# The head weights' four loads issued by ScalarE instead of SyncE, in a cross-attention kernel on eight cores

## The chip, the cores and the metric

The kernel runs on all 8 cores of one Trainium2 chip. Each core computes its own 16 of 128 sequences; the weights go to every core, and no core waits for another. The metric is device time in microseconds of the slowest core, as a median over runs. Before the change it is 142.11 us (3 runs, 141.76 to 142.37).

## What is computed

Two layers. The first is an attention block with 16 heads of 64, whose queries come from `x` and whose keys and values come from `ctx`, with a feed-forward part behind it; the second a single-head cross attention and a self attention. Cut to what matters for the loads:

```python
qn, kn, vn = ln(q, ...), ln(k, ...), ln(v, ...)          # tokens, 128 wide
qh = einsum('btd,hed->bhte', qn, Wq)                     # 16 heads of 64
kh = einsum('btd,hed->bhte', kn, Wk)
vh = einsum('btd,hed->bhte', vn, Wv)
attn = (einsum('bhte,bhse->bhts', qh, kh) + rel_bias[idx]) / 8
out = einsum('bhts,bhse->bhte', softmax(attn), vh)       # then @ fc_w.T + fc_b
x = q + attn_out;  x = x + gelu(ln(x) @ W1.T + b1) @ W2.T + b2
# second layer: cross attention to ctx, a small gelu MLP, self attention, sum
```

## The kernel before

The 1024 tokens of a core are worked on in 4 groups of 256 (two tiles of 128 tokens), numbered 0 to 3. Every engine has one hand-written list of steps, in an order fixed in the code; engines meet only at semaphores. The names used here:

- `xcs` holds the tokens, x and context side by side (256 KB a group). `kq_s` (a view of `hid`) holds the head weights of keys and queries, in four chunks c of two head pairs each; a chunk is 256 KB, 256 contiguous rows of 1 KB in memory. `vf_s` holds the weights of values and output, in two loads of 512 KB (rows of 2 KB). `cols` (43 KB) holds gains, shifts and the relative bias, a row for each partition; `rows` and `ffn` are 512 KB each (rows of 4 KB).
- SyncE (lines 552 to 567) issues all loads but `cols`, in one queue: context 0, head weights 0, x 0, head weights 1 to 3, tokens 1, value weights 0 and 1, tokens 2, rows, tokens 3, ffn, and two tiny ones. ScalarE issues `cols` (line 950) as its first step; then come the table load for Exp (line 943), the scaling of the bias (line 964, waits for cols), and the copies of the head weights.
- TensorE: warm-up products (593), then `transpose_heads` (line 608) for chunks 0, 1 and 2, the transposes of context 0 (648), chunk 3, the transposes of x 0 (639), ten products without use that keep it busy (599), a projection (656), the first value weights (620), transposes of x 1, the second value weights, and then the keys (670 to 672). From there it goes on with keys, scores (704), values (687), probabilities (715), attention (725), feed-forward (746, 755) and the second layer.
- ScalarE copies each transposed chunk to `w_hi` (954), VectorE forms `w_lo` (1157). VectorE's list begins: statistics of context 0 (1195), the bound of the values (1145 to 1152, waits for cols), aggregation of context 0 (1201), statistics of x 0, and so on, with the low halves of the chunks between. GpSimd raises the variances to -1/2 (1467), after it scaled two columns of cols (1446).
- Semaphores: `x_loaded[g]` and `ctx_loaded[g]` are one and the same for g of 1 to 3, and two for g = 0; `kq_loaded[c]`, `cols_loaded`, `vf_loaded[q]` one for each load.

Of the kernel before, what the change touches and what calls it, by code (L numbers as in the profile page):

```python
# [24 lines left out]
HC = HP // HQ  # L25
# [5 lines left out]
G = NSEQ * SEQ // GT  # L31
# [79 lines left out]
def slots(u):  # L111

    t, n = UNITS[u]
    return slice(t, t + n)
# [17 lines left out]
def xattn_kernel(nc, xc, heads_kq, heads_vf, cols_in, rows_in, ffn_in, fc1b_in, fc2_in, out):  # L132
    with ExitStack() as ctx:
        def sb(name, shape, dt=F32):
            return ctx.enter_context(nc.sbuf_tensor(name, shape, dt))

        def sem(name):
            return ctx.enter_context(nc.semaphore(name))
# [31 lines left out]
        xcs = sb("xcs", [P, G, 2, NJ, D])  # L170
# [65 lines left out]
        kq_s = stage[:, 0:2 * HP * D].rearrange("p (q a h d) -> p q a h d", q=2, a=2, d=D)  # L236
# [5 lines left out]


        x_loaded = [sem(f"x_loaded{g}") for g in range(G)]
        ctx_loaded = [x_loaded[g] if g else sem("ctx_loaded0") for g in range(G)]
        kq_loaded = [sem(f"kq_loaded{c}") for c in range(HQ)]
        cols_loaded = sem("cols_loaded")
        vf_loaded = [sem(f"vf_loaded{q}") for q in range(2)]
# [67 lines left out]
        def by_weight(tile):  # L316
            return tile.rearrange("p (a h e) -> p a h e", a=2, e=P)
# [99 lines left out]
        def to_read(engine, place):  # L417

            b, before = place
            engine.wait_ge(filled[b], before + 1)  # L420
            return bank[b]
# [101 lines left out]
        def x_epsilon(add, g):  # L523
            add(z_rs[:, g, 0], z_mv[:, g, 0, :, 1], x_steps[g], 4)
# [13 lines left out]
        @block.sync  # L538
        def _(sp):
            def load_xc(g):  # L540
                sp.dma_start(xcs[:, g], xc[g]).then_inc(x_loaded[g], 16)

            def load_kq(c):
                q, at = c // 2, c % 2 * HC
                sp.dma_start(kq_s[:, q, :, at:at + HC], heads_kq[q].rearrange("a p h d -> p a h d")[:, :, at:at + HC])\
                    .then_inc(kq_loaded[c], 16)

            def load_vf(q):
                heads = slice(q * HP // 2, (q + 1) * HP // 2)
                sp.dma_start(vf_s[:, :, heads], heads_vf.rearrange("a p h d -> p a h d")[:, :, heads]).then_inc(vf_loaded[q], 16)  # L550

            sp.dma_start(xcs[:, 0, 1], xc[0][:, 1]).then_inc(ctx_loaded[0], 16)
            load_kq(0)
            sp.dma_start(xcs[:, 0, 0], xc[0][:, 0]).then_inc(x_loaded[0], 16)
            load_kq(1)
            load_kq(2)
            load_kq(3)
            load_xc(1)
            load_vf(0)
            load_vf(1)  # L560
            load_xc(2)
            sp.dma_start(rows[:], rows_in[:, 0:R_VB]).then_inc(rows_loaded, 16)
            load_xc(3)
            sp.dma_start(ffn[:], ffn_in).then_inc(ffn_loaded, 16)
            sp.wait_ge(zeros_set, 3)
            sp.dma_start(fc2t[0:H1 + 1, :], fc2_in).then_inc(small_loaded, 16)
            sp.dma_start(fc1b[:], fc1b_in).then_inc(small_loaded, 16)

            def store(u):
                t, n = UNITS[u]  # L570
                sp.wait_ge(out_ready[u], n)
                sp.dma_start(out[t // NJ, :, t % NJ:t % NJ + n], ot[:, slots(u)]).then_inc(out_stored, 16)

            store(0); store(1); store(3); store(2)
            sp.wait_ge(out_stored, 16 * NU)

        @block.tensor
        def _(pe):
# [206 lines left out]
            def cross_scores(u, freed):  # L785
                g, _, span = of_group(u)
                to, done = place(CROSS_AT[u], freed)
                pe.wait_ge(act_steps[u], 2)
                if u in RAW:
                    pe.wait_ge(*xkc_out(g))  # L790
                    small_scores(u, to, fT[:, all_tokens(u)], xkc[:, RAW_GROUPS.index(g), span]).then_inc(done, 1)
                else:
                    small_scores(u, to, fT[:, all_tokens(u)], xk[:, g, span]).then_inc(done, 1)
# [138 lines left out]
        def _(act):  # L932
# [8 lines left out]
            def exp_table():  # L941

                nc.scalar.preload_act_table(ACT.Exp)
# [5 lines left out]
            def load_cols():  # L949
                act.dma_start(cols[:], cols_in).then_inc(cols_loaded, 16)  # L950

            def heads_high_half(c):
                from_ = to_read(act, HEADS_AT[c])
                activation(w_hi[:, c], by_weight(from_), ACT.Copy).then_inc(qk_steps[c], 1)
# [7 lines left out]
            def scale_bias():  # L962
                act.wait_ge(cols_loaded, 16)
                activation(relb, relb, ACT.Copy, scale=SCALE0).then_inc(bias_scaled, 1)

            def queries_in(g):
                act.wait_ge(cols_loaded, 16)
                from_ = to_read(act, X_AT[g])
                if g >= 2:
                    act.wait_ge(qn_steps[g - 2], 3)  # L970
                activation(qn32[:, g % 2, :], from_[:, 0:GT], ACT.Identity, bias=col(QB), scale=col(QG)).then_inc(qn_steps[g], 1)
                activation(qn_hi[:, g, :], from_[:, 0:GT], ACT.Identity, bias=col(QB), scale=col(QG)).then_inc(qn_steps[g], 1)

            def keys_in(g):
                act.wait_ge(cols_loaded, 16)
                from_ = to_read(act, CTX_AT[g])
                if g >= 2:
                    act.wait_ge(kn_steps[g - 2], 3)
                activation(kn32[:, g % 2, :], from_[:, 0:GT], ACT.Identity, bias=col(KB), scale=col(KG)).then_inc(kn_steps[g], 1)
                activation(kn_hi[:, g, :], from_[:, 0:GT], ACT.Identity, bias=col(KB), scale=col(KG)).then_inc(kn_steps[g], 1)  # L980

            def context_in(g):
                act.wait_ge(cols_loaded, 16)
                from_ = to_read(act, CTX_AT[g])
                activation(xk[:, g, :], from_[:, 0:GT], ACT.Identity, bias=col(XB), scale=col(XG)).then_inc(xk_ready[g], 1)
# [9 lines left out]
            def xf_copy(g):  # L995
                from_ = to_read(act, XF_AT[g])
                act.wait_ge(zeros_set, 2)
                activation(xf[:, g, :, 0:H1], from_[:, 0:NJ * H1].rearrange("p (j h) -> p j h", h=H1), ACT.Copy).then_inc(xf_ready[g], 1)
# [107 lines left out]
            def c_in(u):  # L1106
                from_ = to_read(act, CN_AT[u])
                activation(cT[:, all_tokens(u)], from_[:, tokens(u)], ACT.Identity, bias=col(CB), scale=col(CG))\
                    .then_inc(act_steps[u], 1)

            load_cols(); exp_table(); scale_bias(); heads_high_half(0); heads_high_half(1); heads_high_half(2)
            keys_in(0); heads_high_half(3); context_in(0); x_epsilon(add_epsilon, 1); queries_in(0); xf_copy(0)
            values_in(0); ctx_epsilon(add_epsilon, 1); queries_in(1); keys_out(0, 0); x_epsilon(add_epsilon, 2)
            keys_in(1); keys_out(0, 3); context_in(1); values_in(1); keys_out(0, 6); keys_out(0, 7)
# [411 lines left out]
def build_program(shapes):  # L1526
    nc = bass.Bass("TRN2", target_bir_lowering=False)
    args = [nc.dram_tensor(f"in_{name}", shape, F32, kind="ExternalInput").ap() for name, shape in shapes.items()]
    args.append(nc.dram_tensor("out", (G, P, NJ, D), F32, kind="ExternalOutput").ap())
    xattn_kernel(nc, *args)  # L1530
    return nc
# [15 lines left out]
```

## Time and profile before

| | |
|---|---|
| median of 3 runs | 142.11 us (141.76 to 142.37) |
| the profiled execution | 143.46 us |
| its span (first to last instruction), slowest core | 141.9 us (cores 139.4 to 141.9) |
| busy, slowest core | TensorE 130.1 us (92%), VectorE 114.3 (81%), ScalarE 86.9 (61%), GpSimd 64.7 (46%) |
| read from memory | 4.24 MB, nearly all in the first 20 us |

Times in the rows are microseconds from the start of the span. PE is TensorE's products, PEld its weight loads, DVE VectorE, ACT ScalarE, POOL GpSimd, SPq and ACTq the queues of SyncE and ScalarE, whose times are those of issue. L608 is line 608 of the kernel. A line that begins with a start and a duration may merge several instructions (x4). What stands in brackets is the idle time of that engine just before, and what ended it.

### The profile page before, as it was taken

What the parts mean: (1) busy time and instruction counts of PE and PEld (TensorE: products, weight loads), DVE (VectorE), ACT (ScalarE), POOL (GpSimd) and SP (SyncE); (2) the same over time, 40 slices, a digit from 0 to 9 for tenths busy, and PEclk for the clock granted to TensorE, in tenths of its full rate; (3) what the DMA queues carried; (4) which work ended last, traced back from release to release, by engine and by line L of the source; (5) the groups of instructions that cost most, each with busy time, mean ns of one, the idle gap of its engine ahead of it and who ended that gap; (6) DMA issues with size and microseconds to landing.
All of it is one profiled execution on the core that took longest, in us unless ns stands there. A gap on an engine that the chain in (4) does not pass through costs nothing.

```text
span 141.9 us, 4978 instructions; the slowest of 8 cores (139.4 to 141.9 us)
## 1 busy us (share of the span) xinstructions
PE 130.1 (92%) x1665; PEld 113.2 (80%) x1665; DVE 114.3 (81%) x302; ACT 86.9 (61%) x178; POOL 64.7 (46%) x81
## 2 busy tenths in 40 slices
PE   5819999997999999899999999999999999979990
PEld 5718999996766889796899976899889788768770
DVE  5437899898899999899999999956815578877972
ACT  3206868898266556924373028996599857785950
POOL 2811489997172002450500385698952121644630
PEclk9985799999999999999999999999999999999999
DMA  2599940000000000000000000000000000010003
GB/s 84 102 266 307 288 152 6 2 0 5 5 0 5 2 0 5 5 0 2 5 0 7 5 0 5 0 5 0 0 5 2 0 2 0 5 37 2 5 0 111
DMA packets 3913, 5.07 MB, mean 36 GB/s; under 512 B 429, under 2 KB 2738, under 8 KB 3890
## 3 DMA queue, kind: packets, MB, share of 16 engines
q1 hardware_dynamic: 3746, 4.72, 11.5%
q8 instruction: 14, 0.23, 0.7%
q14 instruction: 9, 0.07, 0.2%
q10 hardware_dynamic: 144, 0.04, 0.1%
HBM read 4.24 MB, written 0.52 MB: 34 GB/s over the span
## 4 chain that ended last, share of the span: by engine, by line
PE 84%; DMA 5%; issue 3%; DVE 3%; SPq 1%; ACT 1%; DVEq 0%; ACTq 0%
PE banks L687 15%; PE banks L725 11%; PE banks L704 7%; PE banks L670 6%; PE banks L671 5%; PE banks L715 5%; PE banks L672 5%; PE banks L746 5%; DMA hid<-in_heads_kq 5%; PE banks L755 5%; PE banks L599 3%; PE banks L608 2%; PE banks L854 2%; PE banks L620 2%; PE banks L863 1%
## 5 line engine op out<-in xcount | busy, mean ns | idle before, releaser
L429 POOL TENSOR_TENSOR prob<-prob,b_mx 128x1024 f32<-128x1024 f32 x7 | 13.4, 1908 | 19.5 <-DVE b_mx L1267 19.4
L1015 ACT ACTIVATE vbuf<-banks 128x512 f32<-128x512 f32 x15 | 8.8, 595 | 16.4 <-PE banks L687 16.2
L1007 ACT ACTIVATE kbuf<-banks 128x512 f32<-128x512 f32 x18 | 10.8, 598 | 7.6 <-PE banks L672 6.9
L725 PE MATMUL banks<-vbuf,probT 128*64 128x128 f32 x256 | 15.3, 274 | 0.1
L725 PEld LDWEIGHTS banks<-vbuf,probT 128*64 128x64 f32 x256 | 14.1, 137 | 1.0 <-issue 0.7
L687 PE MATMUL banks<-vfc_hi,vn_hi 128*64 128x512 f16 x64 | 13.2, 379 | 0.0
L687 PE MATMUL banks<-vfc_lo,vn_hi 128*64 128x512 f16 x64 | 13.2, 379 | 0.0
L687 PE MATMUL banks<-vfc_hi,vn_lo 128*64 128x512 f16 x64 | 13.2, 379 | 0.0
L1260 DVE SCALAR_TENSOR_TENSOR prob<-banks,cols 128x512 f32<-128x512 f32 x16 | 10.6, 684 | 1.9 <-PE banks L704 1.9
L1245 DVE COPY vbuf<-banks 128x512 f32<-128x512 f32 x17 | 11.1, 676 | 0.3 <-PE banks L687 0.3
L704 PE MATMUL banks<-kbuf 64*64 64x64 f32 x512 | 9.9, 222 | 1.3 <-issue 1.3
L704 PEld LDWEIGHTS banks<-kbuf 64*64 64x64 f32 x512 | 8.7, 134 | 2.6 <-issue 2.0
L1019 ACT ACTIVATE prob<-prob 128x1024 f32<-128x1024 f32 x8 | 8.5, 1062 | 3.2 <-POOL prob L429 3.0
L1467 POOL TENSOR_TENSOR c_rs<-c_rs,neg_half 128x2 f32<-128x2 f32 x4 | 3.9, 979 | 13.7 <-DVE c_rs L1206 11.3
L670 PE MATMUL banks<-qn_hi,w_lo 128*128 128x256 f32 x32 | 9.8, 307 | 0.0
L1267 DVE TENSOR_REDUCE b_mx<-prob 128x16 f32<-128x1024 f32 x8 | 9.7, 1209 | 0.0
L1271 DVE TENSOR_REDUCE b_sum<-prob 128x16 f32<-128x1024 f32 x8 | 9.6, 1206 | 0.0
L1237 DVE COPY kbuf<-banks 128x512 f32<-128x512 f32 x14 | 9.3, 676 | 0.3 <-PE banks L672 0.3
L1467 POOL TENSOR_TENSOR z_rs<-z_rs,neg_half 128x2 f32<-128x2 f32 x8 | 5.6, 702 | 8.5 <-ACT z_rs L939 4.9
L671 PE MATMUL banks<-kn_lo,w_hi 128*128 128x256 f32 x32 | 9.1, 283 | 0.0
L670 PE MATMUL banks<-kn_hi,w_lo 128*128 128x256 f32 x32 | 9.0, 283 | 0.0
L672 PE MATMUL banks<-kn_hi,w_hi 128*128 128x256 f32 x32 | 9.0, 283 | 0.0
(186 smaller groups left out, 381.1 us busy)
## 6 DMA issues: line engine op xcount, KB each, us to landing
hid<-in_heads_kq SPq DMA_DIRECT2D x4, 256.0 KB, 7.8
hid<-in_heads_vf SPq DMA_DIRECT2D x2, 512.0 KB, 9.8
xcs<-in_xc SPq DMA_DIRECT2D x3, 256.0 KB, 10.2
rows<-in_rows SPq DMA_DIRECT2D x1, 512.0 KB, 11.8
ffn<-in_ffn SPq DMA_DIRECT2D x1, 512.0 KB, 13.2
out<-hid SPq DMA_DIRECT2D x4, 128.0 KB, 2.1
xcs<-in_xc SPq DMA_DIRECT2D x2, 128.0 KB, 5.2
cols<-in_cols ACTq DMA_DIRECT2D x1, 43.0 KB, 3.3
```

Source lines behind the costliest of these rows:

```text
L429: engine.tensor_tensor(prob[:, t % PROBS], prob[:, t % PROBS], b_mx[:, t, :].unsqueeze(2).to_broadcast((P, H, SEQ)), ALU.subtract).then_in ...
L670: mm(dst, low, hi[:, g, :], start=True, stop=False)
L671: mm(dst, high, lo[:, g, :], start=False, stop=False)
L672: last = mm(dst, high, hi[:, g, :], start=False, stop=True)
L687: last = mm(half(to, par), left[:, g, at:at + SEQ], right[:, n * HP // 2:(n + 1) * HP // 2, par, :], start=(k == 0), stop=(k == 2))
L704: last = mm(half(bank[b], seq)[:, hp * SEQ:(hp + 1) * SEQ], half(kbuf, head)[:, g % 2, hp, 1, at:at + SEQ], half(kbuf, head)[:, g % 2, hp, ...
L725: last = mm(half(to, par)[:, 0:D], probT[:, t % 2, hp, par * SEQ:(par + 1) * SEQ], vbuf[:, (2 * t + par) % VRING, hp, :], start=(hp == 0), ...
L1007: activation(kbuf[:, g % 2, hp], from_.rearrange("p (a t) -> p a t", a=2), ACT.Copy).then_inc(k_evac_act, 1)
L1245: nc.vector.tensor_copy(vbuf[:, s % VRING, n * HP // 2:(n + 1) * HP // 2, :], by_head(from_)).then_inc(v_evac_dve, 1)
L1260: nc.vector.scalar_tensor_tensor(out=prob[:, t % PROBS].rearrange("p (k a) s -> p k a s", a=2)[:, :, head], in0=from_.rearrange("p (k s) - ...
L1267: nc.vector.tensor_reduce(b_mx[:, t, :], prob[:, t % PROBS], AX_X, ALU.max).then_inc(soft_steps[t], 1)
L1271: nc.vector.tensor_reduce(b_sum[:, t, :], prob[:, t % PROBS], AX_X, ALU.add).then_inc(soft_steps[t], 1)
```

## The change

The four loads of head weights leave SyncE's list and are issued by ScalarE, the first ahead of cols, three behind it, all ahead of the table load. SyncE loads tokens 0 in one piece, x and context together, as it does for the other groups, and the extra semaphore for context 0 goes away. What is loaded, where to, and who waits for which chunk stay as they were.

```diff
-        ctx_loaded = [x_loaded[g] if g else sem("ctx_loaded0") for g in range(G)]
+        ctx_loaded = x_loaded
...
-            def load_kq(c):
-                q, at = c // 2, c % 2 * HC
-                sp.dma_start(kq_s[:, q, :, at:at + HC], heads_kq[q].rearrange("a p h d -> p a h d")[:, :, at:at + HC])\
-                    .then_inc(kq_loaded[c], 16)
...
-            sp.dma_start(xcs[:, 0, 1], xc[0][:, 1]).then_inc(ctx_loaded[0], 16)
-            load_kq(0)
-            sp.dma_start(xcs[:, 0, 0], xc[0][:, 0]).then_inc(x_loaded[0], 16)
-            load_kq(1)
-            load_kq(2)
-            load_kq(3)
+            load_xc(0)
             load_xc(1)
             load_vf(0)
...
+            def load_kq(c):
+                q, at = c // 2, c % 2 * HC
+                act.dma_start(kq_s[:, q, :, at:at + HC], heads_kq[q].rearrange("a p h d -> p a h d")[:, :, at:at + HC])\
+                    .then_inc(kq_loaded[c], 16)
...
-            load_cols(); exp_table(); scale_bias(); heads_high_half(0); heads_high_half(1); heads_high_half(2)
+            load_kq(0); load_cols(); load_kq(1); load_kq(2); load_kq(3); exp_table(); scale_bias(); heads_high_half(0); heads_high_half(1); heads_high_half(2)
```

## Rows read from the trace of the kernel before

**Rows 1.** Spans of the cores, with the mean granted clock of TensorE.
```profile
core 1: 141.9 us, clock 0.976
...
core 3: 141.3 us, clock 0.996
```
**Rows 2.** The chain that ended last, in order of time: start, duration, what.
```profile
2.47 7.38 DMA hid<-in_heads_kq
```
**Rows 3.** Timeline of core 1, TensorE, 10 to 19 us: start, duration, instruction.
```profile
10.09 1.09 PE L608 MATMUL banks<-ident,hid 128*128 128x128 f32 x4 [3.68 <-DMA hid<-in_heads_kq]
...
12.72 1.06 PE L608 MATMUL banks<-ident,hid 128*128 128x128 f32 x4
...
13.58 0.63 PE L639 MATMUL banks<-ident,xn 128*128 128x128 f32 x2
...
19.09 0.38 PE L670 MATMUL banks<-qn_hi,w_lo 128*128 128x256 f32 x1
```
**Rows 4.** Waits of TensorE from 19 us on: total, times, longest.
```profile
PE banks L704 <- issue: 1.3, 2, 0.7
```
**Rows 5.** Timeline of core 1, issues of loads: start, time of issue.
```profile
1.06 0.40 SPq L552 DMA_DIRECT2D xcs<-in_xc  x1
1.06 0.40 ACTq L950 DMA_DIRECT2D cols<-in_cols  x1
...
2.47 1.45 SPq L545 DMA_DIRECT2D hid<-in_heads_kq  x3
...
4.47 2.42 SPq L550 DMA_DIRECT2D hid<-in_heads_vf  x2
```
**Rows 6.** DMA queues of the page: packets, MB, share of 16 engines.
```profile
q1 hardware_dynamic: 3746, 4.72, 11.5%
...
q10 hardware_dynamic: 144, 0.04, 0.1%
```
**Rows 7.** Windows of core 1, the last columns TensorE's clock, DMA share, GB/s.
```profile
0.00:10.00 10.00, 4.94 (x24) 4.73 (x24) 4.12 (x18) 2.14 (x3) 4.46 (x15) 0.96 0.56 137
...
0.00:14.00 14.00, 8.61 (x40) 8.06 (x41) 7.33 (x27) 4.13 (x8) 5.15 (x16) 0.83 0.70 189
...
0.00:17.00 17.00, 11.61 (x62) 11.04 (x64) 10.21 (x38) 6.54 (x14) 6.54 (x18) 0.80 0.74 205
...
0.00:20.00 20.00, 14.61 (x95) 13.64 (x96) 12.57 (x43) 8.67 (x18) 8.24 (x21) 0.83 0.73 210
4.00:6.00 2.00, 2.00 (x12) 2.00 (x11) 1.34 (x9) 0.26 (x1) 1.83 (x4) 1.00 0.19 56
10.00:18.00 8.00, 7.67 (x48) 7.03 (x48) 6.45 (x23) 5.40 (x13) 2.21 (x3) 0.62 1.00 304
```
**Rows 8.** Issues of the page and of the timeline: the load of rows.
```profile
rows<-in_rows SPq DMA_DIRECT2D x1, 512.0 KB, 11.8
...
7.88 0.76 SPq L562 DMA_DIRECT2D rows<-in_rows  x1
```
**Rows 9.** Timeline of core 1: first readers of context 0, cols and x 0.
```profile
1.50 1.28 ACT L943 ACT_TABLE_LOAD   x1 [1.50 <-PEq L1527]
...
4.27 0.48 DVE L1195 BATCH_NORM_STATS2 z_st<-xcs 128x6 f32<-128x128 f32 x2 [0.79 <-DMA xcs<-in_xc]
4.44 0.26 ACT L964 ACTIVATE cols<-cols 128x64 f32<-128x64 f32 x1 [1.66 <-DMA cols<-in_cols]
...
6.37 0.71 POOL L1467 TENSOR_TENSOR z_rs<-z_rs,neg_half 128x2 f32<-128x2 f32 x1 [0.28 <-DVE z_rs L1206]
...
9.31 0.49 DVE L1195 BATCH_NORM_STATS2 z_st<-xcs 128x6 f32<-128x128 f32 x2 [3.09 <-DMA xcs<-in_xc]
```
**Rows 10.** Timeline of core 3, TensorE: chunks 0 and 3, first keys.
```profile
8.53 1.09 PE L608 MATMUL banks<-ident,hid 128*128 128x128 f32 x4 [2.59 <-DMA hid<-in_heads_kq]
...
12.26 1.06 PE L608 MATMUL banks<-ident,hid 128*128 128x128 f32 x4
...
18.59 0.39 PE L670 MATMUL banks<-qn_hi,w_lo 128*128 128x256 f32 x1
```

## The prediction

> **What bounds the kernel now.** I read the spans of the cores first: core 1 is the slowest, 141.9 us, at a mean granted clock of 0.976, and core 3 is 0.6 us behind it at 0.996 [rows 1]. Then the chain that ended last, from its start: after the first issues it is one transfer of the head weights, 7.38 us long, that ends at 9.85 us, and from there it is TensorE nearly without a break [rows 2]. TensorE's timeline shows what hangs on that transfer: it sat idle 3.68 us until the second chunk of head weights was in and started on it at 10.09; the fourth chunk follows at 12.72, the transposes of x at 13.58, and the first product of keys (line 670) at 19.09 [rows 3]. From there on the longest waits of TensorE for one thing are 1.3 us, in two pieces [rows 4]. So the kernel has a head of 19 us that is set by loads, and a body of 123 us that is set by TensorE's own work. Whatever moves the first product of keys moves the end by as much; whatever only reaches other engines' work in the head moves nothing.
>
> **What the head waits for.** SyncE issues in the order tokens of context 0, head weights 0, tokens x 0, head weights 1 to 3, tokens 1, value weights (two), tokens 2 and so on, 0.4 to 0.5 us each, until the second value load, where the pair takes 2.42 us because the queue is full [rows 5]. All that is in one queue, so a chunk of head weights waits for nothing but what stands ahead of it: for chunk 1 that is 128 + 256 + 128 KB, its own 256 KB and the 43 KB of cols, 811 KB or 0.83 MB. The page shows the grain of the work: 3746 packets on q1 and 144 on q10, which is the queue of ScalarE [rows 6]. That is one packet for each contiguous row: cols is 128 rows plus 16 closing packets, and the head weights (2 x 128 rows a chunk) have rows of 1 KB, tokens and value weights of 2 KB, rows and ffn of 4 KB.
>
> **How fast bytes come.** Running totals from the windows of core 1: 137 GB/s x 10 us = 1.37 MB by 10 us, 2.65 MB by 14, 3.49 MB by 17, 4.20 MB by 20; between 4 and 6 us nearly nothing moves (56 GB/s), and from 10 to 18 it is 304 GB/s, the engines busy all the time [rows 7]. Chunk 1 landed at 9.85, when 1.35 MB had come, though 0.83 MB would do: the last of 16 engines lags, and instructions are fetched too, together 0.52 MB. The load of rows checks that: 3371 KB = 3.45 MB had to come, it landed at 7.88 + 11.8 = 19.7 us [rows 8], at 4.14 MB, a lag of 0.69 MB. I use 0.52 MB.
>
> **The change part by part.** Five edits.
> (1) Four issues leave SyncE's queue (three of them take 1.45 us [rows 5]), and two halves of tokens 0 become one load, 0.4 us less. SyncE's later loads are issued some 2 us earlier. Nothing is computed sooner by it: the engines are busy moving bytes anyway. Its price is that these bytes are in line earlier, beside the head weights.
> (2) ScalarE issues five loads instead of one, at 0.4 to 0.5 us each, so from 1.06 to about 3.4 us; behind them stand the table load (1.28 us, at 1.50 us before), the scaling of the bias and the first copy of head weights. Table done at about 4.7 us; the first work after it was at 4.44 us, and waited for cols [rows 9]. Cost on the path: 0, covered by the wait for cols and chunk 0. Were both there at once, it would be 0.3 us.
> (3) Context 0 comes with x 0, as one load of 256 KB. Before, context 0 was in at 4.27 us and x 0 at 9.31 us [rows 9]; the pair comes near the latter or sooner. The vector work on context (0.5 us of statistics and 0.3 us of aggregation) then stands ahead of that on x. Hidden, see (5).
> (4) The four chunks of head weights are now in a queue of their own, and the bytes of the other queue are served beside them instead of behind them. This is the term of the sum. Before, chunk 3 needed 128 + 256 + 128 + 768 + 43 = 1323 KB. How two queues share is not shown by the trace of a single large one. The nearest rows: cols on ScalarE's queue and context 0 on SyncE's were issued in the same instant, have 128 rows each, but 43 against 128 KB, and their first readers start at 4.44 and 4.27 us [rows 5, 9]; as many packets, as long a time. I take it so that the queues take turns packet by packet. Then, when chunk 3 is through (256 + 128 + 3 x 256 = 1152 packets), 1152 packets of SyncE's queue are through too: tokens 0, tokens 1, both value loads, tokens 2, rows, tokens 3 (128 + 128 + 256 + 256 + 128 + 128 + 128), which is 2560 KB. With 1067 KB of its own that is 3627 KB = 3.71 MB, and with the lag 4.23 MB: 20.0 us. Two queues may fill the hole at 4 to 6 us: (304 - 56) GB/s x 2 us = 0.50 MB, worth 1.6 us at 304 GB/s. So chunk 3 lands between 18.4 and 20.0 us; I take 18.6, as most of the hole should go when there are two queues with work. TensorE started on it at 12.72. Delay: 5.9 us.
> (5) By the same count chunk 0 comes at 9.7 us, cols (behind chunk 0 in its queue) at about 11, chunk 1 at 13.1, chunk 2 at 15.7. VectorE waits for cols before the aggregation of context 0 and with that before all of x 0, GpSimd before its powers, ScalarE before its first copy. From cols (4.44) to the power of context 0 it was 2.6 us; from the start of x's statistics (9.31) to the transposes of x (13.58) 4.3 us [rows 3, 9]; so x is ready at about 11 + 1.3 + 0.5 + 4.3 = 17.1 us, under the cover of chunk 3 by 1.5 us. Without the cover this would be the path. That a late chunk 0 alone costs nothing, core 3 shows: there TensorE began it at 8.53 us, and still had chunk 3 at 12.26, before core 1 [rows 10].
>
> **Between chunk 3 and the keys.** The end of chunk 3's transposes to the first keys is 19.09 - 13.78 = 5.31 us on core 1, where the granted clock was 0.62 on the mean of 10 to 18 us, so for much of it at the lower level of 1.2 GHz; it is 18.59 - 13.32 = 5.27 us on core 3, which kept the 2.4 GHz nearly throughout (0.996) [rows 1, 3, 7, 10]. What sets it is a chain over ScalarE's copy, GpSimd's power, VectorE's normalisation of x 1 and the last products of the value weights, all behind chunk 3 on their engines; it moves as a block. So the clock costs nothing here; only if it is still low when the keys begin, up to 1 us more.
>
> **Sum.** Span 141.9 + 5.9 = 147.8 us; the profiled execution took 143.46 us, 1.35 over the median 142.11; it would be 149.4, and the median 148.0 us.
>
> A sentence of the Trainium skill belongs here ("DMA: Bandwidth & Descriptors", Queues, rings and completion order): each engine goes round the queues that have work, but drains a whole packet of some 9 to 17 descriptors before it changes. A chunk of head weights has 256 rows over 16 engines, 16 each, so by that rule whole loads would alternate; what the profile calls a packet is a single row by my count above. This is the rival B.
>
> **The rivals.**
> A, forecast: turns by packet, 147 to 150 us. For it: cols and context 0. Chance 0.42.
> B: turns by whole load. Ahead of chunk 3 stand its own 1067 KB and tokens 0, tokens 1, value weights (two), tokens 2, 1792 KB: 2.93 + 0.52 = 3.45 MB, 16.9 us; 4.2 us late: 146.3 us, or 145.2 with the hole filled. Chance 0.22.
> C: equal bytes. 2134 KB = 2.19 + 0.52 = 2.71 MB, 14.2 us: 1.5 us late, 143.6 us. Against it: cols with a third of the bytes would have been in well before context 0. Chance 0.12.
> D, faster: the hole at 4 to 6 us comes from one queue starving the engines, and the small queue of head weights gets ahead of the long one. Chunk 3 then needs little beyond 1067 KB instead of 1323 and has 0.5 MB of the hole: up to 2.4 us earlier; but the value weights and tokens come behind it and TensorE's transposes of the four chunks take 1.1 us each, so 1.5 us is left: 140.6 us. It decides if ScalarE's queue gets over three quarters of the bytes until 10 us. For it: the hole itself. Against it: twelve loads on the other queue. Chance 0.14.
> E: no change, 142.1 us: the engines, the bytes and their total are the same, and the end of the loads at 20 us doesn't move; only issue time is saved. Chance 0.10. The Trainium skill says it so ("DMA: Bandwidth & Descriptors", Issuing engines are not separate DMA queues): several issuing engines only save the time of issue. The trace agrees in the total (busy engines from 10 to 18 us [rows 7]), but not in the order, on which the head depends.
>
> **How the numbers follow.** Slower: A, B, C; faster: D; within 0.5% (0.7 us, what a measurement of this kernel can tell): most of E and a rest of C. Chances: faster 0.14, same 0.10, slower 0.76. Range 143.0 to 150.0 us: it leaves out D, E and the tail of A. A alone: 147 to 150.
>
> **What would show it.** In the changed profile TensorE's fourth group of line 608 starts at 17.5 to 20 us (A), at 16 to 17 (B), at 14 (C), before 12.7 (D); the first reader of cols at about 11 us; the first line 670 as much later as the fourth group; from there to the end as many us as before, 122.8. Wrong it would be if the fourth group doesn't move, or if the body gets longer or shorter by over 1 us.

## The result, and the profile after

The changed kernel takes 151.26 us (4 runs, 150.63 to 152.31), against 142.24 us for the kernel before on the same chips: ratio 1.062, 95% interval 1.057 to 1.067. It is 9.0 us slower. The forecast was slower, 148.0 us with a range of 143 to 150; the time lies 1.3 us above the range. In some executions the cores of one die run at a lower clock; ratios leave such executions out, and where a trace is of one (e8) the other die is read.

The spans of the cores after, beside [rows 1]; core 4 is the slowest now, and seven of the eight have a mean clock of 0.95 or less, where the lowest was 0.970 before.

```profile
core 0: 148.4 us, clock 0.942
core 1: 146.8 us, clock 0.947
core 2: 148.2 us, clock 0.935
core 3: 149.1 us, clock 0.927
core 4: 149.1 us, clock 0.993
```

The chain that ended last, after (start, duration, what). It is [rows 2] again, a transfer of head weights, but the one of chunk 3, and 15.80 us long instead of 7.38; behind it stand the ten products without use (line 589 now) and the value weights (610) with about twice the time that they took before.

```profile
3.06 15.80 DMA hid<-in_heads_kq
18.87 0.24 issue
19.11 1.08 PE banks L598 x4
20.20 0.43 PE banks L629 x2
20.62 2.07 PE banks L589 x10
22.69 0.65 PE banks L646 x4
23.34 2.01 PE banks L610 x16
25.35 0.62 PE banks L629 x2
25.97 1.87 PE banks L610 x16
27.84 0.32 PE banks L660
```

The waits of core 4 after, 0 to 20 us (total, times, longest): TensorE waits 9.5 us for head weights, and three engines wait for cols, which nothing but ScalarE waited for before.

```profile
PE banks L598 <- DMA hid<-in_heads_kq: 9.5, 4, 6.0
...
ACT cols L959 <- DMA cols<-in_cols: 3.2, 1, 3.2
DVE v_bound L1140 <- DMA cols<-in_cols: 3.1, 1, 3.1
POOL cols L1441 <- DMA cols<-in_cols: 2.9, 1, 2.9
```

The queues of the page after (packets, MB, share), beside [rows 6]: 1232 of the packets and 1.09 MB now run on q10, ScalarE's queue.

```profile
q1 hardware_dynamic: 2514, 3.67, 8.4%
q10 hardware_dynamic: 1232, 1.09, 2.9%
```

After the keys have begun no new wait appears: TensorE's largest one from 27 us on is 1.0 us in two pieces. From the first keys to the end it is 149.1 - 27.8 = 121.3 us on the slowest core, against 141.9 - 19.1 = 122.8 us; on the median core it is 121.4 against 122.5 us. The body is 1.1 to 1.5 us shorter, not longer, for a reason that was not found (in the kernels below it is 121.3 to 122.4 us). So all of the loss is in the head. Read on every core, as a median of eight, the stations are these; they are used for all kernels below:

| | before | after |
|---|---|---|
| first transposes of chunk 0 start | 5.9 us | 6.7 us |
| first use of cols on VectorE | 4.4 | 8.1 |
| transposes of chunk 3 start (lowest, highest core) | 11.9 (11.4, 12.7) | 18.8 (17.9, 19.3) |
| from their end to the first keys | 5.3 | 7.4 |
| first keys | 18.1 | 27.0 |

The first keys are about 9 us later: 6.9 us by chunk 3 and 2.1 us by what comes between chunk 3 and the keys. The kernel's 9.0 us are not the same 9. In the two profiled executions the slowest core is 7.2 us longer (141.9 and 149.1) and the median core 7.9 us (140.5 and 148.3), since the shorter body takes some back. The medians of the runs are 9.0 us apart because the profiled execution before was 1.2 us above its median and the one after 0.6 us below.

### The profile page after: what moved, and what is told of

The parts are those of the page before. It is cut to its first block, busy times and chain, and to the rows that moved or that the text cites. A ratio compares the mean times of both kernels' runs of the same rounds, so it can differ in the third digit from the quotient of the medians.

```text
span 149.1 us, 4977 instructions; the slowest of 8 cores (146.8 to 149.1 us)
## 1 busy us (share of the span) xinstructions
PE 132.8 (89%) x1665; PEld 116.7 (78%) x1665; DVE 114.6 (77%) x302; ACT 87.1 (58%) x178; POOL 64.5 (43%) x81
## 3 DMA queue, kind: packets, MB, share of 16 engines
q1 hardware_dynamic: 2514, 3.67, 8.4%
q10 hardware_dynamic: 1232, 1.09, 2.9%
## 4 chain that ended last, share of the span: by engine, by line
PE 79%; DMA 11%; DVE 3%; issue 2%; ACTq 1%; ACT 1%; DVEq 0%
PE banks L677 14%; DMA hid<-in_heads_kq 11%; PE banks L715 10%; PE banks L694 6%; PE banks L660 6%; PE banks L736 5%; PE banks L661 5%; PE banks L705 5%; PE banks L662 5%; PE banks L745 5%; PE banks L589 3%; PE banks L610 3%; PE banks L844 2%; PE banks L646 1%; PE banks L862 1%
## 5 line engine op out<-in xcount | busy, mean ns | idle before, releaser
L677 PE MATMUL banks<-vfc_hi,vn_lo 128*64 128x512 f16 x64 | 13.8, 379 | 0.0
L677 PE MATMUL banks<-vfc_lo,vn_hi 128*64 128x512 f16 x64 | 13.8, 379 | 0.0
L677 PE MATMUL banks<-vfc_hi,vn_hi 128*64 128x512 f16 x64 | 13.7, 379 | 0.0
L598 PE MATMUL banks<-ident,hid 128*128 128x128 f32 x16 | 4.3, 427 | 9.5 <-DMA hid<-in_heads_kq 9.5
L1462 POOL TENSOR_TENSOR z_rs<-z_rs,neg_half 128x2 f32<-128x2 f32 x8 | 5.6, 699 | 14.3 <-ACT z_rs L929 13.1
L598 PEld LDWEIGHTS banks<-ident,hid 128*128 128x128 f32 x16 | 2.9, 216 | 10.9 <-issue 10.9
```

Source lines behind the costliest of these rows:

```text
L677: last = mm(half(to, par), left[:, g, at:at + SEQ], right[:, n * HP // 2:(n + 1) * HP // 2, par, :], start=(k == 0), stop=(k == 2))
L1462: tt(rs, rs, neg_half[:, 0:rs.shape[1]], ALU.pow).then_inc(steps, 1)
```

## The experiments

**Theory and rivals.** The queues of SyncE and ScalarE are served in turns, as many packets from one as from the other, a packet being one contiguous row; so the small 1 KB rows of the head weights get a third of the bytes beside rows of 2 KB, and less beside rows of 4 KB (theory 1). The 2.1 us come from TensorE's clock, which falls in the long waits (theory 2). Rivals: equal bytes; turns by whole loads; ScalarE's queue is slow by itself; late cols or late context 0 is the loss.

**Tokens 0 in one load, alone (e1_merged_tokens).** The kernel before with only this part of the change.

```diff
-            sp.dma_start(xcs[:, 0, 1], xc[0][:, 1]).then_inc(ctx_loaded[0], 16)
-            load_kq(0)
-            sp.dma_start(xcs[:, 0, 0], xc[0][:, 0]).then_inc(x_loaded[0], 16)
+            load_xc(0)
+            load_kq(0)
```

> The kernel before with one part of the change alone: tokens 0 as one load of 256 KB at the head of SyncE's queue, head weights behind it on the same queue. Turns by packet: chunk 3 needs the same 1323 KB as before, so the fourth group of head transposes starts near 12.5 us and the time is that of before, 142 us (141 to 143). Rival, that the late context 0 (with x 0, not alone) is a good part of the loss: 144 us or more.

Measured: ratio 0.990 (0.985 to 0.996), faster than expected. Context 0 late costs nothing; on the contrary, chunk 3's transposes start at 10.6 us (median) instead of 11.9. The window view shows a difference there: between 4 and 6 us, where core 1 before moved 56 GB/s [rows 7], core 0 of this kernel moves 248 (median of its cores 196, from 125 to 300).

```profile
4.00:6.00 2.00, 1.94 (x10) 1.65 (x9) 1.37 (x10) 0.22 (x1) 1.82 (x4) 1.00 0.93 248
```

So the change holds a gain of 1% and a loss of 1.0618 / 0.9903 = 7.2%, some 10 us: the new queue's price is larger than the result shows.

**Cols first on ScalarE's queue (e2_cols_first).**

```diff
-            load_kq(0); load_cols(); load_kq(1); load_kq(2); load_kq(3); exp_table(); scale_bias(); heads_high_half(0); heads_high_half(1); heads_high_half(2)
+            load_cols(); load_kq(0); load_kq(1); load_kq(2); load_kq(3); exp_table(); scale_bias(); heads_high_half(0); heads_high_half(1); heads_high_half(2)
```

> The changed kernel with cols issued first on ScalarE's queue and the four chunks behind it. Turns by packet: cols lands near 4.5 us instead of 8.2, chunk 3 stays at 19 us, the time stays at 151 us (150 to 152). Rival, that the late cols, for which VectorE, GpSimd and ScalarE wait some 3 us each, is part of the loss: 148 to 149 us.

Measured: ratio 1.049 (1.044 to 1.055), 150.4 us. Cols is used at 4.9 us instead of 8.1, chunk 3 comes at 18.0 instead of 18.8 us. Three engines no longer wait 3 us, and it gives back 0.9 us by the times, 1.8 us by the two ratios. Chunk 3 is 0.8 us earlier here and the first keys 0.6 us (26.5 and 27.0), so little or nothing of that is from cols itself: late cols is not the loss.

**SyncE holds its later loads (e3_sync_holds).**

```diff
             load_xc(0)
+            sp.wait_ge(kq_loaded[2], 16)
             load_xc(1)
```

> The changed kernel, but SyncE issues tokens 0 and then nothing until chunk 2 has landed. Turns by packet (or any sharing): only 128 packets of SyncE's queue are served beside the head weights, chunk 3 needs 1323 KB as before and its transposes start at 11 to 13 us; TensorE idles less and the clock is as before; 141 to 143 us, if value weights and tokens 1, issued near 10 us, come in time (needed at 16 and 14 us); up to 145 if not. Rival, that ScalarE's queue is slow by itself: chunk 3 stays beyond 16 us and the time above 148 us.

Measured: ratio 1.018 (1.012 to 1.024), 146.1 us. Chunk 3's transposes start at 10.4 us (9.7 to 11.7), 8.4 us sooner than in the changed kernel, with the same loads on the same ScalarE queue: the queue is not slow, it is the company. The time is above the 145 us given for late value weights, and they are what is late; timeline of core 4, TensorE:

```profile
9.68 1.02 PE L599 MATMUL banks<-ident,hid 128*128 128x128 f32 x4
...
16.62 2.08 PE L611 MATMUL banks<-hid 64*128 64x128 f32 x16 [2.85 <-DMA hid<-in_heads_vf]
```

**SyncE's rows at 1 KB (e4_rows_1kb).** The changed kernel, the same bytes, but tokens and value weights in halves.

```diff
-                sp.dma_start(xcs[:, g], xc[g]).then_inc(x_loaded[g], 16)
+                for a in range(2):
+                    sp.dma_start(xcs[:, g, a], xc[g][:, a]).then_inc(x_loaded[g], 16)
...
+                for k in range(2):
+                    heads = slice(q * HP // 2 + k * HP // 4, q * HP // 2 + (k + 1) * HP // 4)
```

> The changed kernel with tokens and value weights loaded in halves, so that every packet of SyncE's queue that competes is 1 KB like those of the head weights, not 2 KB; the bytes are the same. Turns by packet: 1152 packets of SyncE are now 1152 KB instead of 2560 KB, chunk 3 needs 2219 KB = 2.27 MB, with a lag of 0.5 MB 2.77 MB: its transposes start at 14 to 15.5 us instead of 19.1, and the time is 145 to 148 us. Rival, equal bytes: nothing changes, 19 us and 151 us. Rival, turns by whole load: 1835 KB, 12.8 us.

Measured: ratio 1.022 (1.016 to 1.027), 146.0 us. Chunk 3's transposes start at 13.2 us (10.6 to 13.8), against 18.8. The page of this kernel shows the same bytes on q1 in more packets, 3634 instead of 2514:

```profile
q1 hardware_dynamic: 3634, 3.67, 8.8%
q10 hardware_dynamic: 1232, 1.09, 3.0%
```

Equal bytes would have changed nothing. The value lies a little under the 14 us expected, between that and the 12.8 us of whole loads, so this run doesn't tell these two apart.

**Head weights' rows at 2 KB (e9_heads_2kb).** The changed kernel, with two loads of 512 KB for the four of 256 KB.

```diff
-                q, at = c // 2, c % 2 * HC
-                act.dma_start(kq_s[:, q, :, at:at + HC], heads_kq[q].rearrange("a p h d -> p a h d")[:, :, at:at + HC])\
-                    .then_inc(kq_loaded[c], 16)
+                act.dma_start(kq_s[:, q], heads_kq[q].rearrange("a p h d -> p a h d")).then_inc(kq_loaded[q], 16)
```

> The changed kernel with the head weights in two loads of 512 KB, rows of 2 KB instead of 1 KB, on ScalarE's queue; the bytes of both queues are untouched. Turns by packet: ScalarE's queue now has 640 packets, and with them 640 of SyncE's go through, 1280 KB instead of 2560 KB; both head loads need 2347 KB = 2.40 MB, 2.9 MB with the lag: chunk 2 and 3 are transposed from 14 to 15.5 us on, and the time is 145 to 148 us. Rival, turns by equal bytes or by whole loads: 18 to 19 us as in the changed kernel, 150 us or more.

Measured: ratio 1.022 (1.016 to 1.028), 146.3 us. Core 1, TensorE:

```profile
7.14 1.06 PE L598 MATMUL banks<-ident,hid 128*128 128x128 f32 x8 [1.71 <-DMA hid<-in_heads_kq]
12.36 1.09 PE L598 MATMUL banks<-ident,hid 128*128 128x128 f32 x4 [4.15 <-DMA hid<-in_heads_kq]
```

The second load is there at 12.2 to 14.2 us, when in the changed kernel chunk 1 arrives and two more follow by 19. The first load has 512 KB in 256 packets and is used at 6.7 to 7.8 us (median 7.0), where the changed kernel's 256 KB, in 256 packets too, were used at 5.9 to 7.8 (median 6.7). With the neighbour queue unchanged, it is much more the number of packets that sets the time than the bytes.

Against equal bytes this is clear. Against whole loads it is not, although the expectation says so: by whole loads the second load would need 1067 KB of its own and tokens 0, tokens 1 and the first value weights, 1024 KB, which is 2.66 MB with the lag, near 14 us, much what was measured. What tells these two apart is in the trace of the changed kernel. From 13 to 15 us its core 4 moved (packets, MB, share):

```profile
q1 hardware_dynamic: 204, 0.55, 76.4%
q10 hardware_dynamic: 199, 0.19, 27.3%
```

The packets are equal in number, the bytes are not. At 2.7 KB a packet on the mean, rows of 4 KB are already among those of q1, which is for the greater part past the value weights and in loads of 128 rows, beside chunks of 256 rows on q10; there turns by whole load would give about one packet of q1 for two of q10. From 9 to 14 us the two counts agree within 8% on every core (539 and 535 on core 4). So turns go by packets; whether a turn is a single packet or a few, the counts can't say.

**The queues the other way round (e8_others_on_act).** The kernel of e1, with tokens 1 and the value weights issued by ScalarE.

```diff
-            load_xc(1)
-            load_vf(0)
-            load_vf(1)
...
+            def load_rest():
+                act.dma_start(xcs[:, 1], xc[1]).then_inc(x_loaded[1], 16)
+                for q in range(2):
+                    heads = slice(q * HP // 2, (q + 1) * HP // 2)
+                    act.dma_start(vf_s[:, :, heads], heads_vf.rearrange("a p h d -> p a h d")[:, :, heads]).then_inc(vf_loaded[q], 16)
...
-            load_cols(); exp_table(); scale_bias(); heads_high_half(0); heads_high_half(1); heads_high_half(2)
+            load_cols(); load_rest(); exp_table(); scale_bias(); heads_high_half(0); heads_high_half(1); heads_high_half(2)
```

> The queues the other way round: the kernel of e1 (SyncE: tokens 0, chunks 0 to 3) with tokens 1 and both value weights issued by ScalarE behind cols. Turns by packet, whichever engine issues: until chunk 3 is through, all of ScalarE's 768 packets are too, 256 + 1024 + 43 KB beside 256 + 1024 KB, 2603 KB = 2.67 MB, with the lag 3.2 MB: transposes of chunk 3 start at 14.5 to 16 us, against 9.4 to 11 in e1, and the time is 145 to 147.5 us. Rival, that it matters only which engine issues the head weights: as e1, 141 us.

Measured: ratio 1.019 (1.006 to 1.032), the loss of some 4 us against e1 that was expected. On cores 4 to 7 chunk 3's transposes start at 15.1 us (14.5 to 16.2), against 10.6 in e1. The head weights stand on SyncE's queue here, and are late all the same: which engine issues them doesn't matter.

**Only chunk 3 on ScalarE's queue (e7_last_chunk).** The kernel of e1 with this load moved.

```diff
-            load_kq(3)
...
-            load_cols(); exp_table(); scale_bias(); heads_high_half(0); heads_high_half(1); heads_high_half(2)
+            load_cols(); load_kq(3); exp_table(); scale_bias(); heads_high_half(0); heads_high_half(1); heads_high_half(2)
```

> The kernel of e1 with chunk 3 alone issued by ScalarE behind cols. Turns by packet: chunk 3 is through after 384 packets of its queue and lands early, near 7.5 to 8 us; chunks 0 to 2 give way to it, and all four need the same 1323 KB in sum, so TensorE ends the transposes of the chunks as in e1 and the time is that of e1, 0.99 of before (140.5 to 141.8 us). Rival, that any large load on ScalarE's queue costs: 143 us or more.

Measured: ratio 1.000 (0.996 to 1.004), neither expectation: 1% over e1. The four chunks need the same bytes in sum, as expected, but chunk 0 is now used at 8.2 us (median) instead of 6.4, and TensorE has four groups of transposes to do, 1.1 us each at the low clock. I had counted the bytes and left out this work. Chunk 3's transposes start at 12.0 us instead of 10.6. This cause is read from the trace, where TensorE, from chunk 1 (9.8 us) to chunk 3, waits for a load 0.9 us at most, and 0.5 us on most cores; no run tests it.

**TensorE kept busy (e5_busy).** The changed kernel, loads untouched.

```diff
-            warm_up(); transpose_heads(0, None); transpose_heads(1, None); transpose_heads(2, None)
-            transpose_ctx(0, None); transpose_heads(3, None)
+            warm_up(); transpose_heads(0, None); keep_warm(22, XF_AT[0], None); transpose_heads(1, None); keep_warm(8, XF_AT[0], None); transpose_heads(2, None)
+            transpose_ctx(0, None); keep_warm(5, XF_AT[0], None); transpose_heads(3, None)
```

> The changed kernel with TensorE kept busy while it waits for chunks 1, 2 and 3 (22, 8 and 5 pairs of the products without use, into bank 6, which is free). The loads are untouched, so chunk 3 stays at 18 to 19.3 us. If the low clock is what makes the stretch from the end of chunk 3's transposes to the first keys 7.3 to 7.7 us on most cores instead of 5.0 to 5.6, it is 5.0 to 5.6 us on all cores now and the time falls by 1.7 to 2.3 us to 149 to 149.6 us. Rival, that another engine's chain is longer after the change: the stretch and the time stay (151 us).

Measured: 149.03 us, ratio 1.046 (1.039 to 1.053); the changed kernel was at 1.062. Chunk 3 is where it was, at 18.9 us. From the end of its transposes to the keys it is now 4.9 us on all eight cores, instead of 5.0 to 7.7. First core 0 of the changed kernel, then of this one:

```profile
18.70 1.09 PE L598 MATMUL banks<-ident,hid 128*128 128x128 f32 x4 [1.02 <-DMA hid<-in_heads_kq]
...
20.01 2.27 PE L589 MATMUL banks<-xf 128*124 128x124 f32 x10
...
22.86 2.08 PE L610 MATMUL banks<-hid 64*128 64x128 f32 x16
...
25.49 1.69 PE L610 MATMUL banks<-hid 64*128 64x128 f32 x16
27.11 0.39 PE L660 MATMUL banks<-qn_hi,w_lo 128*128 128x256 f32 x1
```

```profile
19.43 0.63 PE L598 MATMUL banks<-ident,hid 128*128 128x128 f32 x4 [0.88 <-DMA hid<-in_heads_kq]
...
20.11 1.25 PE L589 MATMUL banks<-xf 128*124 128x124 f32 x10
...
21.86 1.16 PE L610 MATMUL banks<-hid 64*128 64x128 f32 x16
...
23.84 1.16 PE L610 MATMUL banks<-hid 64*128 64x128 f32 x16
24.93 0.39 PE L660 MATMUL banks<-qn_hi,w_lo 128*128 128x256 f32 x1
```

The two groups of value weights fall from 2.08 and 1.69 us to 1.16 each. The windows of core 0 show a mean granted clock of 0.52 from 19 to 27 us in the changed kernel and 1.00 from 19 to 25 us in this one. Theory 2 holds, for 2.2 us by the times and 2.3 by the ratios (the two intervals leave some 1.0 to 3.5 us, an estimate).

**Where the hole at 4 to 6 us comes from (e6_halves_adjacent).** The kernel of e1 with tokens 0 in halves, one right behind the other.

```diff
-            load_xc(0)
+            sp.dma_start(xcs[:, 0, 1], xc[0][:, 1]).then_inc(ctx_loaded[0], 16)
+            sp.dma_start(xcs[:, 0, 0], xc[0][:, 0]).then_inc(x_loaded[0], 16)
             load_kq(0)
```

> The kernel of e1 with tokens 0 in two halves of 1 KB rows again, one right behind the other, ahead of the head weights. If what leaves the engines idle from 4 to 6 us before the change (28 to 59 GB/s, against 161 to 300 in e1) is the loading in halves, so that both halves read the same 2 KB rows one after the other, the hole stays and the time is that of before, 142 to 143 us. Rival, that the place of the first chunk between the halves makes the hole: no hole, and the time of e1, 140.8 to 141.6 us.

Measured: ratio 1.000 (0.995 to 1.006): the halves cost the 1% that e1 gained. But the rate from 4 to 6 us is 124 GB/s (median of the cores, 62 to 198), between 51 before and 196 in e1, so by the medians the halves are part of the hole, and the chunk between them another. With the hole half filled the time is that of before, so the hole's depth alone is not the price. Plainer is the first chunk: the same 512 KB are needed for it as in e1, and it is used at 8.5 us instead of 6.4. One issue more ahead of it is 0.4 to 0.5 us of that; what the engines wait for in the rest was not found.

**Versions that beat both (e10_merged_again, e11_merged_warm, e12_merged_heads_2kb).** The kernel of e1 again; e1 with `WARM = 13` instead of 10; e1 with the two head loads of e9 on SyncE's queue.

> The kernel of e1 once more, unchanged, beside the two that follow. Tokens 0 as one load fill the hole at 4 to 6 us: 0.985 to 0.995 of before. Rival, that e1 was luck: 0.995 to 1.005.

> The kernel of e1 with 13 pairs of warm-up products instead of 10, so that TensorE works until near 6.6 us, when chunk 0 comes. It should keep the clock of more cores at the high level: 0.2 to 0.5 us under e1. Rival, that the clock in the head of e1 costs nothing: the time of e1.

> The kernel of e1 with the head weights in two loads of 512 KB with rows of 2 KB on SyncE's queue, for the comparison with e9. Chunk 0 waits for chunk 1 (768 KB instead of 512 KB, 0.7 us more), chunk 3 needs the same bytes in half the packets. Within 0.5% of e1; if long packets move bytes faster, up to 1 us under it. Rival, that TensorE's transposes, which begin later and take 1.1 us each at the low clock, are late: 1 us over e1.

Measured, beside the same runs of the kernel before: 141.96 us, 0.991 (0.988 to 0.995); 140.47 us, 0.984 (0.978 to 0.990); 141.6 us, 0.990 (0.986 to 0.994). The gain of e1 repeats. Long rows alone, in one queue, bring nothing: 2 KB rows pay only where two queues compete. Three more pairs of warm-up products may add 0.7%, though the intervals of e10 and e11 overlap a little. That is 1.5 us where 0.2 to 0.5 was expected; in the trace of e11 chunk 3's transposes take 0.63 us on every core, in place of up to 1.08 in e10, and the first keys start at 16.6 us (median) against 17.1 in e10, which explains 0.5 us of it. The fastest kernel measured here is thus the one before with tokens 0 in one load and a longer warm-up, 1.6% under it, with the head weights left on SyncE's queue.

## Why the prediction was right in direction and short in size

- **What bounds the kernel:** right; all of the loss is in the head. That the body would stay at 122.8 us was not: it was 121.3, and by the prediction's own sign (longer or shorter by over 1 us) that is a miss, of 1.1 us on the median core.
- **Turns by packet, step (4):** right in mechanism, by the packet counts above (204 and 199), by e4 and e9 against equal bytes (rival C), and by e3 and e8 for what competes. Rival B, whole loads, is refuted by the packet counts and by chunk 3 itself: its transposes start at 18.8 us (17.9 at the earliest), where B said 16.9. The size, 18.6 us forecast, is in part luck. Chunks 1 and 2 were forecast without anything off for the hole, at 13.1 and 15.7 us, and their transposes start at 13.0 and 15.9 (median); by the same count chunk 3 was due at 20.0, and only it had 1.4 us taken off. Here the Trainium skill ("DMA: Bandwidth & Descriptors", Queues, rings and completion order) says that an engine goes round the queues that have work and drains a packet of some 9 to 17 descriptors before it changes. The runs agree on the round. If such a packet is an engine's share of one load, as the prediction took it for rival B, the counts don't fit it.
- **The step that failed is "So the clock costs nothing here".** The term was 0 and measured 2.2 us (e5). I compared core 1 before, whose clock was low until some 16 us, with core 3, whose recorded clock was high (0.996). But core 3's own rows show chunk 3's transposes at 1.06 us [rows 10], as long as on core 1, where e5 needs 0.63 at the high clock; only in the ten products without use do the two cores differ (1.32 and 2.26 us). And on both, the value weights (line 620) ran at 1.16 us a group: the low clock covered at most the work ahead of them, which stands beside the chain over ScalarE, GpSimd and VectorE. After the change it reaches over the first group of value weights (2.08 us) and into the second (1.69 to 2.08) on six cores of eight, and there the stretch from chunk 3 to the keys is 7.3 to 7.7 us; on cores 1 and 6, whose value weights still ran at 1.16 us, it is 5.0 and 5.6 us. My comparison was of two cores in which the clock had come back before the work that counts; it said nothing of one in which it had not. The "up to 1 us more" that I allowed was half of it. The lines of the kernel before, core 3 and then core 1:

```profile
13.57 1.32 PE L599 MATMUL banks<-xf 128*124 128x124 f32 x10
...
15.25 1.16 PE L620 MATMUL banks<-hid 64*128 64x128 f32 x16
```

```profile
14.00 2.26 PE L599 MATMUL banks<-xf 128*124 128x124 f32 x10
...
16.54 1.16 PE L620 MATMUL banks<-hid 64*128 64x128 f32 x16
```

- **The delay was taken from the wrong start.** "TensorE started on it at 12.72. Delay: 5.9 us": 12.72 is the slowest core of a profiled execution that itself lay 1.35 us over the median. The median core started at 11.9 us, so that the same landing is a delay of 6.9 us. This is another 1.0 us. 5.9 + 1.0 + 2.1 = 9.0 us is how much later the median core's first keys are. That the medians of the runs differ by 9.0 us too is in part luck, as the body is 1.1 us shorter and the slowest core, not the median one, sets the time.
- **Step (3), tokens 0 as one load, cost 0 on the path:** wrong in sign, a gain of 1% (e1, e10). It hid in the result. The hole at 4 to 6 us is filled by the single load too: I gave that to the second queue, but the rate in the hole is 154 GB/s (median) after the change and 196 in e1 with one queue.
- **Step (5):** chunk 0 was forecast at 9.7 us and cols at 11, and came at 6.7 and 8.1. The lag of 0.52 MB that I added was read from a load that had to go through the hole; that the first loads after the change didn't is my reading of why, and was not tested. That cols is covered by chunk 3 was right (e2).
- **Rival D,** that the small queue gets ahead, and **E,** that only issue time changes: both refuted by the transposes of chunk 3. E has the total right, as the loads end near 19 to 20 us in both; it fails by taking the total for the order.
- **What stays open:** what makes the hole at 4 to 6 us (e6 has it at half depth); why the body is shorter; and why two issues of value weights took 2.42 us before, which the prediction puts down to a full queue, while its row shows the duration alone.

## What to carry to other kernels

Two queues of loads are not an order: each large load on a second queue takes its turns from the first one's urgent loads, packet by packet, so keep what is needed first in one queue in the order of need, or hold back the rest, and give urgent loads rows at least as long as those of their rivals. Count what a late load does to TensorE's clock as its own term, by looking which work still runs at the low level when the wait is over. Judge the level by the duration of equal products, not by the recorded clock. Take the start of a delay from the median core, not from the slowest of one execution, and tell apart turns by packet and by load by counting the packets of both queues in one window.

## What the runs showed of the hardware

- Two busy queues get as many packets each, with rows of 2 and 4 KB in one and of 1 KB in the other: 204 and 199 packets, but 0.55 and 0.19 MB, from 13 to 15 us on core 4 after the change.
- With a neighbour queue full of 2 KB rows, a load of 512 KB in 256 rows is used nearly as early (6.7 to 7.8 us, median 7.0) as one of 256 KB in 256 rows (5.9 to 7.8 us, median 6.7).
- Loading 256 KB of tokens as two loads of 1 KB half rows, one right behind the other, instead of one of 2 KB rows costs 1% of this kernel (e6 against e1); the chunk behind it is used at 8.5 us instead of 6.4.
- The recorded clock isn't always what TensorE ran at: core 4 after the change has 1.00 from 20.2 to 27.8 us, but its first group of line 610 takes 2.08 us, as on core 0 at 0.50. The durations of equal products are the safer reading. Windows and timeline of core 4:

```profile
20.20:27.80 7.60, 7.60 (x51) 6.91 (x50) 4.02 (x10) 4.51 (x11) 4.15 (x6) 1.00 0.01 3
```

```profile
23.27 2.08 PE L610 MATMUL banks<-hid 64*128 64x128 f32 x16
```
